# Second attention's row work in pieces, its maxima turned beside the V product, first attention's loads ahead of stores

### Which function is being tuned?

```python
x = x + 0.5 * _L0_ffn_ref(_layernorm(x), ...)   # base weight + top 2 of 8 rank-16 pairs
x = x + _L0_attn_ref(_layernorm(x), ...)        # 16 heads of 16, causal, weights (q.k)**4 / row sum
x = x + 0.5 * _L0_ffn_ref(_layernorm(x), ...)
x = x + 0.5 * _L1_ffn_ref(_layernorm(x), ...)   # 32 experts, top 6 of them, capacity 256, one shared expert
x = x + _L1_attn_ref(_layernorm(x), ...)        # differential attention, see below
x = x + 0.5 * _L1_ffn_ref(_layernorm(x), ...)
```

```python
p1 = softmax(einsum('bthd,bshd->bhts', q1, k1) * scaling)
p2 = softmax(einsum('bthd,bshd->bhts', q2, k2) * scaling)
attn = einsum('bhts,bshe->bthe', p1, v) - lambda_full * einsum('bhts,bshe->bthe', p2, v)
rms = rsqrt(mean(attn * attn, axis=-1, keepdims=True) + EPS)
attn = attn * rms * subln_weight * (1.0 - LAMBDA_INIT)
return attn.reshape(B, T, E) @ Wo.T
```

### Which lines change?

VectorE's `rows` of the second attention becomes `row_sums`, `row_values` and `row_difference`, which `share` spreads over the steps of this unit and the next, each behind the third maximum of a step; the head sums move from the third step to the fourth. TensorE turns a unit's maxima directly ahead of a V product instead of ahead of the third step, and ScalarE copies them one exponential later. In the first attention the loads of units 2 and 3 each move ahead of one store. Work of the other half of the batch, which runs beside the attentions (`SIDE0`, `post_first`), moves by a step. Between the sublayers (`post0`, `post1`) some instructions change places: half of a base product goes ahead of the gates, `place(0, 0)` ahead of a norm, residual and statistics alternate, counts of the first half of the tokens (`count_first`) go ahead of the others, the exponential goes ahead of the row copies, an exponential of a constant is put behind the square root, and 16 transposes of a constant (`keep_busy`) stand ahead of `post1`.

```diff
-        SIDE0 = {(5, 1): "xt", (5, 3): "out", (7, 2): "ln"}
+        SIDE0 = {(5, 2): "xt", (6, 0): "out", (7, 3): "ln"}
...
             store_half(0, 0, 1)
+            load_unit0(2)
             store_half(0, 1, 0)
-            load_unit0(2)
+            load_unit0(3)
             store_half(0, 1, 1)
-            for u in range(3, 8):
+            for u in range(4, 8):
                 load_unit0(u)
...
@@ TensorE, post0 @@
+                ff_base(0, range(2))
                 ff_turn_gates(1, 0)
-                ff_base(0)
+                ff_base(0, range(2, TB))
...
@@ TensorE, post1 @@
+                keep_busy(16, 6)
                 for i in range(2):
                     transpose_pair(6, 1, i, S["att_ready1"], i + 1, 4 + i)
...
                 turn_logits(1, 1)
-                positions(1, 1)
+                pe.wait_ge(S["res_done1"], 4)
+                count_first(1)
+                positions(1, 1, TB)
...
+            def count_first(n):
+                for i in range(TB):
+                    for k in range(TB):
+                        mm(POS[n][1][:, i, :], ones[:, :], mkb[:, k, :], start=(i == 0 and k == 0), stop=False,
+                           skip_group_check=True)
...
@@ TensorE, second attention, unit @@
                     for j in range(TB):
-                        if j == 2 and u + 1 < UNITS:
-                            turn_maxima(u + 1)
...
                             if m == 2 and j:
...
+                                if j == 2 and u + 1 < UNITS:
+                                    turn_maxima(u + 1)
                                 av(u, j - 1)
...
@@ VectorE, post0 @@
                 choose(0, 0)
+                place(0, 0)
                 norm(2, 1)
-                place(0, 0)
...
@@ VectorE, post1 @@
-                residual(1, 1)
+                for i in range(2):
+                    add_pair(1, 1, i, 6 + i)
+                    dve.wait_ge(S["res_done1"], i + 3)
+                    last = stats(2 + i)
+                ch.link(last)
...
@@ VectorE, second attention @@
+                def share(u, j):
+                    if j == 0 and u >= 2:
+                        row_values(u - 2)
+                    elif j == 1 and u >= 2:
+                        row_difference(u - 2)
+                    elif j == 3:
+                        if u:
+                            row_sums(u - 1)
+                        if u >= 2:
+                            dve.wait_ge(S["u1_sq"], u - 1)
+                            head_sums((u - 2) // 8, (u - 2) % 8).then_inc(S["u1_sum"], 1)
...
                                 maximum(z)
-                            if k < 3:
-                                post_first(u, j, k)
-                        if j == 2 and u >= 2:
-                            dve.wait_ge(S["u1_sq"], u - 1)
-                            head_sums((u - 2) // 8, (u - 2) % 8).then_inc(S["u1_sum"], 1)
-                        if j == 3 and u:
-                            rows(u - 1)
-                        post_first(u, j, 3)
+                            if k == 2:
+                                share(u, j)
+                            post_first(u, j, k)
...
@@ ScalarE, post1 @@
                 deviation(5, 1)
+                act_fn(lam[:, 4:5], one[:, 0:1], ACT.Exp)
...
                 copy_logits(1, 1)
+                exp(1, 1)
                 copy_rows(1)
-                exp(1, 1)
...
@@ ScalarE, second attention, unit @@
-                            if j == 2 and m == 1 and u + 1 < UNITS:
+                            if j == 2 and m == 2 and u + 1 < UNITS:
                                 max_rows(u + 1)
...
@@ GpSimd, second attention @@
-                    if 1 <= u < UNITS - 1:
-                        squares(u - 1)
+                    if u >= 2:
+                        squares(u - 2)
```

More of the change, by code:

```diff
@@ L245, in ring_table @@
                         turns.append(r)
-                if step == 6 * TB + 1:
+                if step == 6 * TB + 2:
                     turns.append(place["out"] // 2)
@@ L561, in ff_turn_gates, with ff_base @@
                 last.then_inc(S["ff_gt"], 1)
-            def ff_base(b):
-                for i in range(TB):
+            def ff_base(b, tiles=range(TB)):
+                for i in tiles:
                     for c in range(C):
@@ L696, in post_first @@
                     at_y = (u, j)
-                    if at_y == (5, 1):
+                    if at_y == (5, 2):
                         bank = ring("xt")
@@ L700, in post_first @@
                             transpose_pair(2, 0, i, S["u0_rows"], 4, bank + i)
-                    elif at_y == (5, 3):
+                    elif at_y == (6, 0):
                         out_pair(0, 0, 0, ring("out"))
-                    elif at_y == (6, 0):
+                    elif at_y == (6, 1):
                         out_pair(0, 0, 1, RING["out"] + 1)
-                    elif at_y == (7, 2):
+                    elif at_y == (7, 3):
                         bank = ring("ln")
@@ L777, in turn_logits, with positions @@
                 nc.tensor.transpose(PS[:, LOGITS[n][b], P:2 * P], lgt[:, b, :], ident[:, :]).then_inc(S[f"g_lt{b}"], 1)
-            def positions(n, h):
+            def count_first(n):
[3 more added lines that the diff above has]
+                           skip_group_check=True)
+            def positions(n, h, first=0):
                 pe.wait_ge(S[f"g_mask{h}"], n + 1)
@@ L783, in positions @@
                     t = TB * h + i
-                    for k in range(t + 1):
+                    for k in range(first, t + 1):
                         last = mm(POS[n][h][:, i, :], (ones if k < t else tri)[:, :], mkb[:, k, :],
-                                  start=(k == 0), stop=(k == t))
+                                  start=(k == 0), stop=(k == t), skip_group_check=True)
                 last.then_inc(S[f"g_pos{h}"], 1)
@@ L1530, in scale_rows, with turned_rows, row_sums, row_values @@
                             .then_inc(S[f"att_ready{b}"], 1)
-                def rows(u):
-                    b, g, par = u // 8, u % 8, u % 2
+                def turned_rows():
+                    return PS[:, 7, :].rearrange("p (i m e) -> p i m e", i=TB, m=MU)
+                def row_sums(u):
                     dve.wait_ge(S["u1_ot"], u + 1)
-                    ot = PS[:, 7, :].rearrange("p (i m e) -> p i m e", i=TB, m=MU)
-                    v.reciprocal(rec[:, par, :, :], ot[:, :, :, HD]).then_inc(S["u1_rec"], 1)
+                    v.reciprocal(rec[:, u % 2, :, :], turned_rows()[:, :, :, HD]).then_inc(S["u1_rec"], 1)
+                def row_values(u):
+                    ot, par = turned_rows(), u % 2
                     dve.wait_ge(S["u1_rec"], u + 1)
@@ L1540, in rows, with row_difference @@
                         .then_inc(S["u1_rows"], 1)
+                def row_difference(u):
+                    b, g = u // 8, u % 8
                     dve.wait_ge(S["u1_rows"], u + 1)
@@ L1550, in post_first @@
                     if at_z == (9, 3, 3):
+                        dve.wait_ge(S["u1_sum"], 8)
                         inverse_rms(0)
@@ L1591, in attn1 @@
                     unit(u)
+                row_values(UNITS - 2)
+                row_difference(UNITS - 2)
                 dve.wait_ge(S["u1_diff"], UNITS - 1)
@@ L1594, in attn1 @@
                 squares(1, 6)
-                rows(UNITS - 1)
+                row_sums(UNITS - 1)
+                row_values(UNITS - 1)
+                row_difference(UNITS - 1)
                 dve.wait_ge(S["u1_diff"], UNITS)
@@ L1785, in attn0 @@
                             act_fn(far, far, ACT.Square).then_inc(S["u0_far"], 1)
-                        if (u, j) == (5, 2):
+                        if (u, j) == (5, 3):
                             for i in range(2):
```

### What does the profiler show before the change?

The page is one execution under the profiler, slowest core; times in us unless marked ns, Lnnn a source line. Parts: engine busy times, 40 slices in busy tenths (PEclk is TensorE's granted clock), DMA queues, the critical chain, the costliest instruction groups (busy, mean ns, idle before and its releaser), DMA issues.

```text
span 910.8 us, 12972 instructions
## 1 busy us (share of the span) xinstructions
PE 772.5 (85%) x4156; PEld 468.6 (51%) x4156; DVE 523.1 (57%) x1356; ACT 420.9 (46%) x861; POOL 395.9 (43%) x431
## 2 busy tenths in 40 slices
PE   6855777867999999974899999988985889999990
PEld 5632233645778787753433333232323668878770
DVE  5795797663234444424598889877854224444431
ACT  3266775333213333345367777776773212323230
POOL 1283100047707676773211223221355635676673
PEclk9996888977999999996999999999998899999995
DMA  8947759943447977754645555211033346887866
GB/s 257 298 134 181 217 109 290 230 142 117 151 118 168 214 176 164 167 77 120 145 113 99 97 101 107 54 25 25 1 119 114 116 155 130 197 200 158 172 119 161
DMA packets 154267, 130.62 MB, mean 143 GB/s; under 512 B 50456, under 2 KB 150360, under 8 KB 153944
## 3 DMA queue, kind: packets, MB, share of 16 engines
q1 hardware_dynamic: 131160, 102.96, 43.4%
q0 software_dynamic: 23040, 26.83, 14.8%
HBM read 78.54 MB, written 55.16 MB: 147 GB/s over the span
## 4 chain that ended last, share of the span: by engine, by line
PE 61%; DVE 11%; issue 7%; DMA 6%; POOL 6%; ACT 5%; SPq 3%; POOLq 0%; DVEq 0%; ACTq 0%
PE PS L852 19%; PE PS L984 6%; PE PS L1042 6%; PE PS L968 6%; PE PS L881 5%; POOL xbuf L2031 5%; PE PS L887 3%; PE PS L842 3%; DVE nm L1490 2%; PE PS L604 1%; PE PS L509 1%; SPq L339 1%; PE PS L733 1%; DMA parts<-W 1%; SPq L350 1%
## 5 line engine op out<-in xcount | busy, mean ns | idle before, releaser
L852 PE MATMUL PS<-stack_mem,W 128*112 128x256 f32 (+1 forms) x768 | 184.9, 384 | 0.0
L1490 DVE TENSOR_REDUCE nm<-PS 128x1 f32<-128x512 f32 x256 | 162.0, 684 | 29.4 <-PE PS L968 29.0
L1927 ACT ACTIVATE e_mem<-PS 128x512 f32<-128x512 f32 x256 | 139.5, 599 | 57.2 <-PE PS L1042 56.4
L852 PEld LDWEIGHTS PS<-stack_mem,W 128*112 128x112 f32 (+1 forms) x768 | 131.9, 182 | 31.2 <-issue 11.2
L2031 POOL DMA_INDIRECT xbuf<-W,idx x96 | 94.2, 981 | 83.4 <-DVE W L1406 54.4
L1434 DVE COPY stack_mem<-PS 128x512 f32<-128x512 f32 x64 | 44.3, 692 | 119.2 <-PE PS L842 119.0
L968 PE MATMUL PS<-stack_mem 96*128 96x512 bf16 x256 | 97.2, 386 | 11.0 <-DVE nm L1490 4.3
L1042 PE MATMUL PS<-stack_mem 99*128 99x512 bf16 x256 | 97.7, 387 | 2.7 <-ACT e_mem L1927 2.4
L1830 ACT ACTIVATE stack_mem<-PS,meta_w 128x256 f32<-128x256 f32 x128 | 50.8, 474 | 97.5 <-PE PS L887 78.6
L1838 ACT ACTIVATE e_mem<-PS 64x256 f32<-64x256 f32 x64 | 24.1, 377 | 116.7 <-PE PS L852 116.7
L2044 POOL DMA_INDIRECT y0a<-stack_mem,meta_i x32 | 49.6, 1551 | 50.9 <-ACT stack_mem L1830 43.6
(11 more groups left out here) (214 smaller groups left out, 1266.7 us busy)
## 6 DMA issues: line engine op xcount, KB each, us to landing
stack_mem<-xbuf SPq DMA_DIRECT2D x64, 289.0 KB, 4.3
xbuf<-empty SPq DMA_DIRECT2D x2, 4624.0 KB, 27.3
parts<-W SPq DMA_DIRECT2D x64, 128.0 KB
stack_mem<-w_dram SPq DMA_DIRECT2D x128, 64.0 KB
stack_mem<-parts SPq DMA_DIRECT2D x32, 192.0 KB
stack_mem<-parts SPq DMA_DIRECT2D x64, 96.0 KB
stack_mem<-w_dram SPq DMA_DIRECT2D x64, 88.0 KB
W<-w_dram SPq DMA_DIRECT2D x1, 3080.0 KB, 15.2
```

The costliest lines, as they stand in the source:

```text
L852: last = mm(PS[0:width, 2 + 2 * (e % 2) + x, to:to + CAP], weights(e, c, lo, width), XBT[e % 2][:, c, :], start=(c == 0), stop=(c == C - 1))
L1490: v.tensor_reduce(nm[:, w % 2, x // MU, x % MU:x % MU + 1], PS[:, row_bank(z), :], AX_X, ALU.max, negate=True).then_inc(S["u1_maxed"], 1)
L1927: act_fn(E[j % 2][:, m, :], PS[:, y % 3, :], ACT.Exp, scale=SCALE1).then_inc(S["u1_exp"], 1)
```

### What were the times without the change?

| | us |
|---|---|
| time before, median of 3 runs | 915.86 (915.54 to 918.53) |
| the profiled execution's own time | 912.89 |
| its span in the profile | 910.8 |
| TensorE (PE) busy | 772.5 (85%) |
| VectorE (DVE) busy | 523.1 (57%) |
| ScalarE (ACT) busy | 420.9 (46%) |
| GpSimd (POOL) busy | 395.9 (43%) |

### What was predicted before the run?

In the second attention TensorE was taken to run in step with VectorE, waiting for maxima with only three PSUM banks for row scores. 9 − 2 + 2 + 2 = 11 us of 915.86 gave 905 us, range 895 to 914.

### Did it help?

Run time went down by 1.6%.

The changed kernel takes 900.94 us (median of 4 runs, 898.25 to 902.94) against 915.70 us before (4 runs, 915.31 to 918.53): a ratio of 0.9836 with a 95% interval of 0.981 to 0.9861, 14.8 us by the medians. The two profiled executions differ by a little less, 912.89 and 901.38 us, spans 910.8 and 899.4. The profiled execution before lies 2.8 us under the median of its kernel, the one after 0.4 us above, which is where the two differences part.

A forecast was written before the change was run, and what follows sets the result against it.

The forecast's parts named there:

- the row work: Second attention: pieces of about 1.4 us a unit, some 0.7 us hidden over some 13 undisturbed units, gain 9 us.
- the turn of the maxima: Second attention: turning maxima beside the V product lengthens VectorE's hole and leaves their DMA less slack, 2 us given back.
- early loads: First attention: the third unit waited 2.26 us for its stack; loading ahead of the stores returns about 2 us.
- the way to a slower kernel: Second attention: maxima reach the stack rows late, stalling 1 us in each of 15 units, 919 us; chance of slower 0.09.
- Behind the second attention: Row copies and table load leave the chain, a 0.9 us shift wait enters; with earlier statistics and counts, about 2 us saved.
- Around the first routing: Between the sublayers, around the first routing: the reordering was counted as zero.

### Why was the prediction right, and where its steps were not?

The forecast was 905 us, 11 us less than before; the kernel took 900.94. The total lies within the stated range, and the second attention was rightly named as the largest gain in the traces (5.6 of 11.4 us). That the sum came so near is in part luck: 9 us were counted for the row work, which made 3.4; 2 us taken off for the turn of the maxima were a gain of 2.1; 2 us for early loads are not shown; and a gain of about 5 us from a part that the forecast left out made up for them.

**Main causes.** Three things made the kernel faster: the second attention's shorter units, the first attention's side work a step later, and the shorter stretch behind the second attention. In ratios to the kernel before, each part alone, the side work made 0.9945 (about 5 us, interval 3 to 7), the second attention's row work in pieces 0.9968 (about 3 us) and its maxima turned beside the V product 0.9971 (about 2.7 us). Putting back the stretch behind the second attention cost 3.3 us by the medians (904.27 against 900.94, ratios 0.9871 and 0.9836, whose intervals overlap) and 2.2 us of chain. The product of the four ratios (the last one 0.9836 over 0.9871) is 0.985, against 0.9836 measured for the whole, so these four account for it within their intervals.

**Second attention, mechanism right.** The forecast said that VectorE idles beside each V product (the product of the exponentials with the values) while its row work (row sums, division, difference) sits in a lump elsewhere, and that pieces put into that idle time would hide 0.7 us a unit. The lump cost TensorE one long step a unit, 3.27 us from V product to V product in place of 2.85. With the pieces alone that step became 2.85 and a unit went from 12.67 to 12.25 us; with the whole change it is 12.00 us. Between V products the score products then start 0.22 us apart; a weight load waits 0.19 us for a maximum in a step, but no product starts later for it, so in such a unit TensorE sets the pace. The forecast also took 3.27 us for every step of a unit. One of the four was 2.85 already, and of the three long ones the row work made one, the turn of the maxima another, and the turn of the rows the third, which is still there (3.34 us).

**Its size, wrong twice.** 9 us were counted for the pieces, 0.7 us in each of 13 undisturbed units, and 2 us taken off for the turn of the maxima. First, the pieces save 0.42 us a unit, and only in eight units, 3.4 us. Second, the turn was a gain, not a loss: alone it shortens a unit from 12.67 to 12.42 us, 2.1 us in eight. The eight units, from the third issue of the maxima's DMA to the eleventh, take 101.3 us in all three profiles without either edit, 97.9 with the pieces, 99.2 with the turn, and 95.9 to 96.0 in all three with both. Behind them, where the normalisation and routing of the first half run beside the units, it takes 96.2 to 98.8 us to the last row sums without either edit and 95.1 to 98.0 with one or both: no saving stands out from what executions differ by. The step that failed was to price the turn by the hole it lengthens on VectorE (the idle time there went from about 0.52 to 0.54 us) and not by what it cost TensorE where it stood, 0.42 us between two score products. That the maxima would reach the stack too late, the way to a slower kernel, did not happen: no score product waits for that DMA in the changed kernel, and only two turns of rows wait for the copy of the maxima, 1.0 us together.

**First attention, a term that the runs do not show.** 2 us were expected from issuing two loads early, because unit 2 waited 2.26 us for its stack. That wait did go: unit 2 starts at 97.2 us in place of 99.3. But unit 3 then waits 1.45 us and unit 4 0.64 for the next loads in the same queue, and unit 5 starts at 125.8 us, later than with the loads put back in the changed kernel (124.0). There four score products take 1.02 us in unit 3 and 1.87 with the early loads, at the clock's lower level of 1.2 GHz: from 104 to 120 us the granted clock is 0.79 and 0.81 in two stretches of 8 us with the early loads, and 0.97 and 1.00 without them. This pair is not the rule, however. In three of the five profiles without the early loads unit 3 waits as long (1.60 to 1.82 us) at the lower clock, and unit 5 starts at 123.5, 124.9 and 125.8 us in the three with them, at 124.0 to 126.3 in the five without. So executions differ here by as much as the term. The totals do not tell nothing from 2 us: with the loads put back the changed kernel took 900.96 us against 900.94, and with the early loads alone the kernel took 914.27 against 916.71, a ratio of 0.9982 with an interval of 0.9954 to 1.001. A wait of 2.26 us on one unit was read as 2 us of the end, without following the queue to the unit after.

**What the forecast did not price: the side work's step.** The transposes of the first half's rows take one of three pairs of PSUM banks that the scores use in turn. Before, ScalarE freed it so late that TensorE stood 2.41 us, and then the output product of 2.75 us ran ahead of the next unit's first scores, so that ScalarE had nothing to do for 4.43 us (1.99 and 2.80 us in the profiles where the clock stayed at 1.00). A step later TensorE waits only 0.46 us for that pair in the changed kernel, and the product runs behind the scores. From the start of unit 5 to that of the last turn of rows the four profiles with the side work a step later take 33.7 to 34.4 us. Those with it in the old place take 36.7 and 36.8 us, or 39.3 and 39.9 where the clock fell to 1.2 GHz for part of the 20 us behind the start of unit 5. So 2.3 to 3.1 us is the order of the work. The further 2.5 to 3.1 us go with the clock (granted 0.86 and 0.83 over those 20 us, 1.00 in all others), and in the kernel before that is not the same in every execution. Why the clock fell in some of these executions and not in others, behind waits of the same 2.4 to 2.6 us, stays open.

**Behind the second attention, right.** 2 us were forecast from the row copies (1.22 us) and a table load (1.28 us) leaving the chain ahead of the exponential, a wait of 0.9 us taking their place, and earlier statistics and counts. From the last row sums to the routing weights it takes 25.7 us in place of 27.9. From the copy of the logits to the exponential it is 1.3 us in place of 2.8, with a wait for the shift of 1.07 us; from the last row sums to that copy it is 18.7 in place of 19.6, and which of the other edits made these 0.9 us was not tried. The Trainium skill, in "ScalarE: Activation LUTs", section "What ACT_TABLE_LOAD costs", gives 1283 ns for the load, and the trace agrees (1.28 us). The same section of the Trainium skill also counts a drain of about 1380 ns with every switch of table set; in the chain with the load put back the copies end at 692.57 us, the load starts at 692.58 and the exponential at 693.88, so none is seen here.

**Around the first routing, right.** The reordering there was counted as zero: from the last turn of rows to the first expert's products it takes 95.2 us before and 94.8 after. No run took it back alone.

### What carries over to other kernels?

Take the cadence of the engine that is nearly always busy, step by step, and price a moved piece of work by what it adds to that cadence in its old place and in its new one; a mean over the stage hides a step of 3.27 us among steps of 2.85. A wait for a load is worth its length only if it does not come back at the next transfers of the same queue, so follow it two units on, and in several executions: here they differed by as much as the gain that was sought. Side work that borrows a buffer from a ring should be placed where its evacuation comes before the ring needs the buffer again; moving it by one step had the largest gain of the single edits here (0.9945), though the intervals overlap.

### What did the runs show of the hardware?

Four small bf16 transposes cost TensorE 0.42 us between two bf16 score products, but some 0.2 us directly ahead of a group of fp32 V products (0.11 us in that step and 0.07 in the next). The first of these products start before the last transpose is listed as starting (549.19 and 549.24 us). The parts of the second attention add in the period to the hundredth: 12.67 less 0.42 less 0.25 is 12.00 us, though one acts on VectorE's order and the other on TensorE's.
